# Mixture of experts: second bias as a product with a row of ones, probability applied by ScalarE at eviction

**Profiler page.** The page is one execution under the profiler, slowest core; times in us unless marked ns, Lnnn a source line. Parts: engine busy times, 40 slices in busy tenths (PEclk is TensorE's granted clock), DMA queues, the critical chain, the costliest instruction groups (busy, mean ns, idle before and its releaser), DMA issues.

```text
span 313.7 us, 4638 instructions
## 1 busy us (share of the span) xinstructions
PE 217.6 (69%) x1641; PEld 137.6 (44%) x1641; DVE 194.9 (62%) x567; ACT 112.3 (36%) x253; POOL 127.2 (41%) x122
## 2 busy tenths in 40 slices
PE   5399367893977889988999899785175102698700
PEld 3296212242533358946555345375164102476600
DVE  0711891559699579068796936989985800089930
ACT  1852223442165561123486565350333100232000
POOL 4000330034565684023331901580570677027773
PEclk9959755598798996555699999995555555999755
DMA  7992000000000000020000196900400111600000
GB/s 244 421 393 77 2 0 0 2 0 2 0 0 2 1 3 2 2 86 0 2 1 1 39 99 88 211 16 2 70 0 3 34 50 35 177 4 9 21 19 14
DMA packets 16170, 16.73 MB, mean 53 GB/s; under 512 B 12051, under 2 KB 14870, under 8 KB 15569
## 3 DMA queue, kind: packets, MB, share of 16 engines
q1 hardware_dynamic: 14261, 14.07, 17.7%
q0 software_dynamic: 1376, 1.43, 1.6%
q10 hardware_dynamic: 510, 0.92, 1.0%
HBM read 12.01 MB, written 4.77 MB: 53 GB/s over the span
## 4 chain that ended last, share of the span: by engine, by line
PE 37%; DVE 26%; POOL 13%; issue 11%; DMA 6%; ACT 4%; POOLq 1%; ACTq 0%; SPq 0%; DVEq 0%
DMA rz<-in_wu 4%; DVE bst L652 4%; POOL expert_slots L427 4%; PE ps L1111 3%; PE ps L1139 3%; PE ps L1247 3%; POOL lrs L351 3%; PE ps L1259 3%; PE ps L1224 3%; POOL out L441 3%; PE ps L1236 3%; DVE rv L935 2%; PE ps L1270 2%; DVE lsqd L662 2%; PE ps L1334 2%
## 5 line engine op out<-in xcount | busy, mean ns | idle before, releaser
L344 POOL TENSOR_TENSOR uu<-hh,lmean 65x512 f32<-65x512 f32 x14 | 14.7, 1053 | 79.2 <-DVE lmean L655 68.0
L358 POOL TENSOR_TENSOR rx<-rxt,rc 128x512 f32<-128x512 f32 x16 | 18.4, 1151 | 51.3 <-DVE rc L815 51.3
L1100 PE MATMUL ps<-c_sb 128*128 128x256 f32 x64 | 20.4, 484 | 19.5 <-DMA expert_slots<-rx,ixs 15.9
L441 POOL DMA_INDIRECT out<-rv x24 | 23.1, 962 | 20.2 <-DVE rv L1082 14.1
L351 POOL TENSOR_TENSOR lrs<-lvs,expo 65x8 f32<-65x8 f32 (+1 forms) x15 | 27.6, 1842 | 6.9 <-DVE lvs L664 6.9
L804 DVE TENSOR_REDUCE mx<-ps 128x8 f32<-128x512 f32 x16 | 10.9, 682 | 24.6 <-PE ps L1224 24.3
L1100 PEld LDWEIGHTS ps<-c_sb 128*128 128x128 f32 x64 | 15.5, 250 | 22.6 <-issue 16.1
L427 POOL DMA_INDIRECT expert_slots<-rx,ixs x16 | 15.9, 991 | 13.8 <-DVE ixs L1060 9.3
L1259 PE MATMUL ps<-ut,rs 128*128 128x390 f32 (+1 forms) x40 | 19.6, 572 | 0.0
L499 ACT COPY rxt<-ps 128x512 f32<-128x512 f32 x16 | 9.4, 588 | 26.8 <-PE ps L1236 26.8
L1089 DVE TENSOR_SCALAR rz<-ps 128x336 f32<-128x336 f32 x8 | 4.0, 501 | 23.2 <-PE ps L1451 23.2
(11 more groups left out here) (213 smaller groups left out, 515.9 us busy)
## 6 DMA issues: line engine op xcount, KB each, us to landing
rx<-in_x SPq DMA_DIRECT2D x3, 1536.0 KB, 12.5
rxt<-in_x SPq DMA_DIRECT2D x1, 1536.0 KB, 19.2
expert_slots<-rxt SPq DMA_DIRECT2D x8, 170.6 KB, 17.6
kernel_windows<-kx SPq DMA_DIRECT2D x1, 1024.0 KB, 13.0
rxt<-kernel_windows SPq DMA_DIRECT2D x1, 1024.0 KB
rv<-expert_slots SPq DMA_DIRECT2D x3, 341.2 KB, 5.5
rs<-in_ffn SPq DMA_DIRECT2D x1, 640.0 KB
rx<-in_w SPq DMA_DIRECT2D x1, 520.0 KB
```

The costliest lines, as they stand in the source:

```text
L358: po.tensor_tensor(pp[p % 2].rearrange("p (h j) -> p h j", h=NH), sx[p % 3].rearrange("p (h j) -> p h j", h=NH), rc[:, p % 3].unsqueeze(2) ...
L441: po.indirect_dma_start(out=tokens_out, out_offset=bass.IndirectOffsetOnAxis(ap=row, axis=0), in_=xb[0:SP, k, D:2 * D], in_offset=None, bo ...
L1100: pe.matmul(bank(b, 256), ident, c128[:, 0:256], start=True, stop=True)
```

**Timings so far.**

- median of 3 runs: 321.03 us (313.05 to 321.45)
- profiled execution, its own time: 315.51 us
- profiled execution, span: 313.7 us
- mean granted TensorE clock: 0.752 of full speed
- TensorE busy: 217.6 us (69%)
- VectorE busy: 194.9 us (62%)
- ScalarE busy: 112.3 us (36%)
- GpSimd busy: 127.2 us (41%)
- GpSimd, output DMAs (L441), 24: busy 23.1 us, idle ahead of them 20.2 us
- experts' stage, from the first transpose to the end: 273.22 us to 313.7 us

**Computes.**

```python
CAPACITY_FACTOR = 1.25
B, L, D = h.shape                      # 32, 65, 64
E = gate_w.shape[1]                    # 8
T = B * L
C = max(1, math.ceil(CAPACITY_FACTOR * T / E))
...
buf = jnp.zeros((E, C, D), dtype=h.dtype).at[idx, pos_safe].set(x, mode='drop')
hmid = jax.nn.relu(jnp.einsum('ecd,edf->ecf', buf, w1) + b1[:, None, :])
ybuf = jnp.einsum('ecf,efd->ecd', hmid, w2) + b2[:, None, :]
pos_g = jnp.minimum(pos, C - 1)
y_tok = ybuf[idx, pos_g] * (prb * kept)[:, None]
y = y_tok.reshape(B, L, D)
y = jnp.nan_to_num(y, nan=0.0, posinf=10000.0, neginf=-10000.0)
...
h = h + _L1_ffn_ref(...)               # the sum is the output
```

**Change tried.** The row `b2e[64]` of the replicated second bias is multiplied by a row of ones (`ut[64]`, set to 1.0 earlier in the kernel) as the first product of each accumulation in `down`, three more products an expert. ScalarE evicts each block from PSUM with an activation Copy, scaled by the probability of the slot's partition, into one of two buffers, and signals `y_ok`. VectorE's `guarded` drops its first two steps and keeps six. `down` of expert e now waits for ScalarE's eviction of e-2, no longer for VectorE.

```diff
         cls_conv = rv[D:L, 6144:6144 + B * D].rearrange("p (b d) -> p b d", b=B)
 
         xb = rv[:, 0:NE * SC * ROW].rearrange("p (c d) -> p c d", d=ROW)
-        fin_, r1_, r2_, okf = (rv[0:SP, 3328 + SC * D * i:3328 + SC * D * (i + 1)].rearrange("p (c d) -> p c d", d=D)
-                               for i in range(4))
+        fin0, fin1, r1_, r2_, okf = (rv[0:SP, 3328 + SC * D * i:3328 + SC * D * (i + 1)].rearrange("p (c d) -> p c d", d=D)
+                                     for i in range(5))
+        fin = (fin0, fin1)
         ok_ = okf.bitcast(U32)
         xe = rz[:, 0:NE * SL].rearrange("p (e s) -> p e s", e=NE)
         hm = [rz[:, 4096 + 768 * i:4864 + 768 * i].rearrange("p (f s) -> p f s", f=2) for i in range(2)]
...
         xe_done, xe_cp, f1_done, f1_ca, f1_cv, f2_done = (sem(n) for n in (
             "xe_done", "xe_cp", "f1_done", "f1_ca", "f1_cv", "f2_done"))
         uc_in, ic_in, id_ok = sem("uc_in"), sem("ic_in"), sem("id_ok")
-        up_ok, up_p, fin_ok, h_out, o_out = sem("up_ok"), sem("up_p"), sem("fin_ok"), sem("h_out"), sem("o_out")
+        up_ok, up_p, y_ok, fin_ok, h_out, o_out = (sem(n) for n in ("up_ok", "up_p", "y_ok", "fin_ok", "h_out", "o_out"))
 
         def bank(i, n=512, rows=128, at=0):
             return ps[0:rows, i, at:at + n]
...
             gate_exp(1)
             chances(1)
             sc.wait_ge(xe_one, 1)
-            for e in range(NE + 1):
+            for e in range(NE + 2):
                 if e < NE:
                     sc.wait_ge(xe_done, e + 1)
                     sc.copy(xe[0:D, e, :], bank(e % 2, SL, D)).then_inc(xe_cp, 1)
-                if e >= 1:
+                if 1 <= e <= NE:
                     sc.wait_ge(f1_done, 2 * e - 1)
                     if e >= 3:
                         sc.wait_ge(f2_done, e - 2)
                     sc.activation(hm[(e - 1) % 2][:, 0, 0:SL], bank(2, SL), ACT.Relu).then_inc(f1_ca, 1)
+                if e >= 2:
+                    w = e - 2
+                    sc.wait_ge(f2_done, w + 1)
+                    if w >= 2:
+                        sc.wait_ge(fin_ok, w - 1)
+                    for c in range(SC):
+                        m = sc.activation(fin[w % 2][:, c, :], bank(4 + w % 2, D, SP, D * c), ACT.Copy,
+                                          scale=xb[0:SP, SC * w + c, 2 * D:2 * D + 1])
+                    m.then_inc(y_ok, 1)
 
 
         @block.vector
...
             def guarded(e):
 
                 k = slice(SC * e, SC * e + SC)
-                y, h = fin_[:, :, :], xb[0:SP, k, D:2 * D]
-                chain(ve.tensor_tensor(y, bank(4 + e % 2, SC * D, SP).rearrange("p (c d) -> p c d", d=D),
-                                       b2e[0:SP, e].unsqueeze(1).broadcast_to([SP, SC, D]), ALU.add))
-                chain(ve.tensor_tensor(y, y, xb[0:SP, k, 2 * D:2 * D + 1].broadcast_to([SP, SC, D]), ALU.mult))
+                y, h = fin[e % 2], xb[0:SP, k, D:2 * D]
                 chain(ve.tensor_scalar(ok_, y, 0.0, 0.0, ALU.mult, ALU.is_equal))
                 chain(ve.tensor_scalar(r1_, y, 0.0, 1.0e4, ALU.is_gt, ALU.mult))
                 chain(ve.tensor_scalar(r2_, y, 0.0, -1.0e4, ALU.is_lt, ALU.mult))
...
                         ve.wait_ge(f2_done, e - 1)
                     ve.tensor_scalar(hm[e % 2][:, 1, 0:SL], bank(3, SL), 0.0, None, ALU.max).then_inc(f1_cv, 1)
                 if e >= 1:
-                    ve.wait_ge(f2_done, e)
+                    ve.wait_ge(y_ok, e)
                     guarded(e - 1)
 
 
...
                 pe.wait_ge(f1_ca, e + 1)
                 pe.wait_ge(f1_cv, e + 1)
                 if e >= 2:
-                    pe.wait_ge(fin_ok, e - 1)
+                    pe.wait_ge(y_ok, e - 1)
                 for c in range(SC):
+                    pe.matmul(bank(4 + e % 2, D, SP, D * c), ut[D:L, 0:2, :].rearrange("p b l -> p (b l)")[:, 0:SP],
+                              b2e[D:L, e, :], start=True, stop=False)
                     for f in range(2):
                         m = pe.matmul(bank(4 + e % 2, D, SP, D * c), hm[e % 2][:, f, SP * c:SP * c + SP],
-                                      w2e[:, e, f, :], start=(f == 0), stop=(f == 1))
+                                      w2e[:, e, f, :], start=False, stop=(f == 1))
                 m.then_inc(f2_done, 1)
 
             for e in range(NE + 2):
```

**Predicted.** The prediction took GpSimd's 24 output DMAs to bound the kernel. On the first expert's path +0.65 (TensorE), -0.72 (VectorE) and +1.0 (ScalarE) made about +0.9 us on 321.03, so 321.9 us, range 313.2 to 323.4.

**Effect.** The kernel now needs 8.9% more time.

| | before | after |
|---|---|---|
| median, runs | 316.70 us (308.86 to 321.45, 6 runs) | 338.62 us (337.96 to 339.48, 6 runs) |
| ratio | | 1.089, 95% interval 1.080 to 1.098 |
| span of the profiled execution | 313.7 us | 336.1 us |
| mean granted clock of it | 0.752 | 0.712 |

The change makes the kernel 22 us slower. In some executions of most kernels here, the one before among them, TensorE's clock falls ahead of the experts' stage and stays low, and the ratios leave out every execution over 1.5% above its kernel's fastest, so that 1.089 stands against the two fastest before (308.86 and 313.05), where the medians give 1.069.

A forecast was written before the change was run, and what follows sets the result against it.

The forecast's parts named there:

- GpSimd's train of 24 output DMAs: Last stage: 24 indirect output DMAs issued by GpSimd, 1.27 us apart, 3.81 us an expert, were claimed to bound the kernel.
- VectorE's saving: VectorE's guard loses two steps, -0.72 us; off the path for every expert except the first, with some 5.7 us of slack.
- TensorE's new period: Second products of later experts: 3.18 us apart becomes 3.83, eating 0.1 us of slack over seven experts against GpSimd's 3.81.
- longer second product: TensorE's second product for each expert: 12 instructions become 18, 1.30 us becomes about 1.95, so +0.65.
- strongest contrary case: TensorE's clock falls in the experts' stage: 7.3 us an expert, kernel near 340 us; slower by over 2% had chance 0.06.
- The start: Whole kernel's time before the change, taken as a median of 321.03 us, to which about 0.9 us was added.
- the prediction's range: Whole kernel's time after the change: 313.2 to 323.4 us, meant to hold the earlier runs' spread of 313.05 to 321.45.
- The three evictions: ScalarE gains three evictions of 112x64 on the first expert's path, about 1.0 us, an estimate from above.
- The first expert's delay: First expert's path to GpSimd's first issue: 0.65 - 0.72 + 1.0, about +0.9 us, moving GpSimd's whole train of issues.

**Why the prediction was wrong.**

A bias product here is the product of the row of the second bias with the row of ones, three for each expert; a block is one of them with the two halves of the second product behind it.

**What bounds the stage: right before, wrong after.** The prediction held that GpSimd's train of 24 output DMAs sets the end, 3.81 us an expert, and that VectorE's saving lies off the path. For the kernel before that was right: with the bias products left out and the rest of the change in place, the kernel took 315.72 us against 316.05, a ratio of 1.001 (0.996 to 1.007). After the change TensorE sets the end, at 7.33 us an expert.

**The step that failed: the clock at which later experts run.** The prediction had TensorE's new period at 3.83 us: 0.65 us of longer second product on a period of 3.18 us seen at full clock. It took the clock of the stage before for the clock after. The granted clock instead fell from 1.00 to 0.50 between 278 and 279 us, and did not come back: 46.00 us of TensorE busy in 46, all at 0.50. The prediction named a fall of the clock as its strongest contrary case, with a period of 7.3 us and about 340 us, and gave it 0.06. It gave no reason for so low a chance and no link from the change to the clock.

**The 7.3 us and the 340 us were near by luck.** The 7.3 is 1.9 times 3.83, and its parts missed in opposite directions. The second product was put at 1.9 times 1.95, so 3.7 us, and took 4.50. The rest was put at 1.9 times 1.88, so 3.6, and took 2.83 (0.56 + 2.27), because the 3.18 us held waits for VectorE that don't stretch with the clock. The start was high too: 321.03 was the median of three executions, and six gave 316.70. The clock of those three was not recorded, but of 36 later ones of the kernel before, the 13 that took 321 us or more had mean clocks of 0.714 to 0.746 and the others 0.748 to 0.779. So the spread that the prediction's range had to hold was itself likely a sign that the clock of this stage is easily lost.

**The main cause: the one-row bias products.** They alone, on the kernel before, took 338.07 us; left out, 315.72; spread over 128 rows with the same count and columns, 316.49. What costs time in them is the change between a product that uses few rows of the array and one that uses most or all: in the trace the weight load behind each such change no longer runs under the products ahead of it. With 64 rows both executions took 338 to 339 us, with 65 rows the median was 314.55, and a block took 0.59 us at full clock, against 0.87 with one row. (The 64 rows began at partition 64 and the 65 at partition 0; no run separates the two.) That the same products also let the clock fall rests on the times (14 of 14 executions with 1, 32 or 64 rows at 334 us or more) and on one profile; why they do stays open, below.

**The size of the second product was off too.** 18 instructions were put at 1.95 us, by the mean of the 12 seen. Where the loads still overlap that was a fair price: with 128 rows they took 1.89 us (275.31 to 277.20). With one row, at full clock, the first expert's took 2.60 us (275.43 to 278.03 in the chain of waits), 0.87 a block. The price of an instruction had been taken from a stream in which each load hides under its neighbour, and this stream was another. The three evictions took 0.72 us together, against 1.0 foreseen. The first expert's delay came out at 1.33 us, from its first second product to GpSimd's first start: 6.41 us (275.36 to 281.77) against 5.08 (274.68 to 279.76), where 0.9 was foreseen.

**How the loss divides.** The start of the stage differs between executions by several us, so the stage is compared and not the whole time. From the first transpose to GpSimd's first output DMA the change took 10.37 us against 9.40, 1.0 more. From the first to the last start of the 24 DMAs (one profile each):

| kernel | TensorE's clock | us an expert | first to last start, us |
|---|---|---|---|
| before | 1.00 to 294 us | 3.81 | 29.17 |
| before, without the warm-up products | 0.50 | 4.98 | 35.79 |
| changed, bias products over 128 rows, 127 of them zeros | 0.50 | 6.11 | 42.34 |
| changed | 0.50 from 279 us on | 7.33 | 49.61 |

So the low clock alone is worth 6.6 us, the added products at that clock another 6.6, the lost overlap 7.3, and with the first expert's 1.0 that is the 21.4 us by which the stage grew. The share of the lost overlap is a little low, as the changed kernel's first expert still ran at full clock; with 64 rows, at 0.50 from the start, the 24 starts spanned 50.46 us. At full clock the added products cost nothing: with 65 rows the kernel took 314.55 us against 315.93. The lost overlap alone would make a period of 4.04 us there (0.29 + 1.15 + 2.60, rows of the first experts), an estimate of 1.2 us over the five full periods against GpSimd's 3.81; no run had it. The low clock lifts TensorE above GpSimd's 3.81 us, and from there each added microsecond of period counts about six times (1.17, 1.13 and 1.22 us gave 6.6, 6.6 and 7.3).

**What stays open.** The clock also falls at the entry of the stage, in kernels without such products too: to judge by time and mean clock in 13 of 36 executions of the kernel before, and with 65 or 128 equal rows in 3 of 20 (329.9, 332.4 and 333.4 us). With 1, 32 or 64 rows all 14 executions took 334 us or more, which falls at the entry at that rate would hardly give. That the products let a clock fall that had survived the entry is seen in one profile, that of the change; with 1 row alone, 32 and 64 rows the profiled execution had lost it before. Why the clock falls in a stream in which the rows show TensorE busy without a gap is not known; that the array stands still around each change of rows would fit, and no run measured it. The Trainium skill, in "TensorE: Matmul & The Clock Gate", section "Why this matters for your kernels", lays a fall of the clock to idle gaps between bursts of products. By that rule the clock would have held, and the time, by the rows of this kernel, been about 319 us (an estimate: 316.7, 1.3 for the first expert, 1.2 for the longer period); here it fell with no gap in TensorE's rows from 272.45 us on, and the measurement decides.

**What to carry to other kernels.**

A bias folded in as a one-row product is not free where it stands between products over all rows: spread it over more than half the height of the array, from partition 0 (equal rows times 1/n, or one row of ones among zeros). Over 128 equal rows it cost the same columns here and the kernel took 316.49 us instead of 338.62. A busy TensorE in the rows is no proof that its clock holds; read the granted clock of the stage, and ask of a change to TensorE's stream what the stage costs at 0.50, even if its engine has slack at 1.00. When an engine off the path is relieved at TensorE's cost, look first whether the relief can move the end at all; here it could not.

**What the runs showed of the hardware that was not expected.**

- The step between 64 rows (from partition 64) and 65 rows (from partition 0): a block of three products took 1.50 us at clock 0.50 with 1 and with 64 rows and 1.12 with 128; at clock 1.00 it took 0.87 with 1 row and 0.59 with 65 and 128.
- TensorE's clock stays at 0.50 through long stretches with hardly a gap: 40 us with TensorE busy for 39.83 in the kernel before without its warm-up, 46 us of 46 in the changed one. The same stage, begun at 1.00, holds 1.00 for 20 us with TensorE busy for less, 18.36 of 20 us in the kernel before (274 to 294). Without the six warm-up products of 128x256 ahead of the stage the kernel before took 322.71 us against 315.93, a ratio of 1.030 (1.015 to 1.044).
- Zeros in the stationary tile need not lower the clock: with 127 zero rows of 128 one execution took 314.09 us at mean clock 0.784, as 128 equal rows did in one of their fastest (313.69 at 0.784). The other lost the clock ahead of its first such product.
